# Segment attention: 128-wide products as plain float32 matmuls, and the linear memory read by key-query feature products

## What was changed

The four kinds of 128 x 128 products of the stage are made by one matmul each, whose operands are float32 tensors as they are: `qT`, `kT`, `v` and `probT` are no longer kept as two parts. The bank of a projection is free after ACT's copy alone. The memory is not formed any more: PE multiplies the key features of the first segment with the query features of the second (`lin_ps`), DVE multiplies with the reciprocals of the denominators (`linear`), and PE multiplies with `v`. With that the transposes of `sk`, the division of the transposed features and of the memory, and POOL's division of the query features go. `zq` is now made from `zf`, a tensor of its own, so the denominators are still the two-part product of before. The projections, the denominators, the transposes of the probabilities and all other stages stay as they are. The core of the diff:

```diff
         lin_ps = psum("lin")
         den_ps = psum("den")
         am_ps = [lin_ps, den_ps]
...
@@ POOL
-            def split_sq(g, par):
-                pool.wait_ge(sig_done, 4 * g + 2)
-                alone(pool, lone["pool"])
-                hi, lo = sqp[par]
-                pool.tensor_copy(hi[:, :, :], sq[:, :, :]).then_inc(sq_hi, 1)
-                pool.wait_ge(sq_hi, g + 1)
-                pool.tensor_tensor(lo[:, :, :], sq[:, :, :], hi[:, :, :].bitcast(F32),
-                                   ALU.subtract).then_inc(sq_ready, 1)
...
@@ ACT
-                        if not (isinstance(gc, int) and gc == 0):
-                            act.wait_ge(zq_ready if kind == Q else skt_done, gc)
...
                         act.activation(r3(e[:, j], P), half, ACT.Exp)
-                        act.activation(r3((sq if kind == Q else sk)[:, j], P), half, ACT.Relu)
-                    act.activation(dst, src[:, :], ACT.Copy).then_inc(hi_done, 1)
+                        act.activation(r3((sq if kind == Q else sk)[:, j], P), half, ACT.Relu).then_inc(half_done, 1)
+                    act.activation(dst, src[:, :], ACT.Copy).then_inc(emptied, 1)
...
-                act.wait_ge(skt_done, g + 1)
-                act.activation(skp[0][:, :, :], r3(ad_ps[0][:, :], P), ACT.Copy).then_inc(skt_hi, 1)
...
-                    act.activation(probT[0][:, h], s_ps[h][:, :], ACT.Copy).then_inc(pt_hi, 1)
-                for h in range(2):
-                    act.wait_ge(mem_done, 2 * g + h + 1)
-                    act.activation(mem[0][:, h], mem_ps[h][:, 0:256], ACT.Copy).then_inc(mem_hi, 1)
+                    act.activation(probT[:, h], s_ps[h][:, :], ACT.Copy).then_inc(pt_ready, 1)
...
@@ DVE
-                dve.wait_ge(skt_hi, g + 1)
-                dve.tensor_tensor(skp[1][:, :, :], r3(ad_ps[0][:, :], P), skp[0][:, :, :].bitcast(F32),
-                                  ALU.subtract).then_inc(sk_ready, 1)
+                dve.wait_ge(den_done, g + 1)
                 for h in range(2):
+                    of_head = slice(h * 256, (h + 1) * 256)
+                    dve.reciprocal(rec[:, of_head], den_ps[:, of_head]).then_inc(rec_done, 1)
                     dve.wait_ge(exp_done, 2 * g + h + 1)
                     dve.reciprocal(rr[:, h, :], rs[:, h, :]).then_inc(rr_done, 1)
+                dve.wait_ge(rec_done, 2 * g + 2)
+                dve.tensor_tensor(linear[:, :], lin_ps[:, :], rec[:, :], ALU.mult).then_inc(lin_ready, 1)
                 if nxt:
-                    project(g + 1, Q)
-                    project(g + 1, K, (0,))
-                for h in range(2):
-                    dve.wait_ge(pt_hi, 2 * g + h + 1)
-                    dve.tensor_tensor(probT[1][:, h], s_ps[h][:, :], probT[0][:, h].bitcast(F32),
-                                      ALU.subtract).then_inc(pt_ready, 1)
...
+                    sigma(g + 1, Q)
+                    sigma(g + 1, K)
                 for h in range(2):
                     dve.wait_ge(am_done, 2 * g + h + 1)
-                    dve.reciprocal(rec[:, :], mem_ps[h][:, 256:512]).then_inc(rec_done, 1)
-                    dve.wait_ge(rec_done, 2 * g + h + 1)
-                    dve.tensor_tensor(amr[:, :], mem_ps[h][:, 0:256], rec[:, :],
-                                      ALU.mult).then_inc(amr_done, 1)
-                    dve.wait_ge(amr_done, 2 * g + h + 1)
                     dve.wait_ge(ad_read, 2 * g + h + 1)
...
-                if nxt:
-                    project(g + 1, V)
...
@@ PE
-                        pe.wait_ge(freed, f - 1)
+                        pe.wait_ge(emptied, f - 1)
...
-                        mm = mm3(pe, s_ps[h][:, tok], both(qT, slice(None), h, tok),
-                                 both(kT, slice(None), h, tok))
+                        mm = pe.matmul(s_ps[h][:, tok], qT[:, h, tok], kT[:, h, tok], start=True, stop=True)
...
                 if not start:
-                    pe.wait_ge(ad_read, 2 * g - 1)
+                    pe.wait_ge(att_done, 2 * g)
                 for h in range(2):
                     for b in range(2):
-                        i = 2 * h + b
-                        mm = pe.transpose(ad_ps[0][:, i * P:(i + 1) * P], sk[:, h, b * P:(b + 1) * P], ident[:, :])
-                mm.then_inc(skt_done, 1)
+                        at = slice(b * P, (b + 1) * P)
+                        mm = pe.matmul(lin_ps[:, of_pair(h, b)], sk[:, h, at], sq[:, h, at], start=True, stop=True)
+                mm.then_inc(lin_done, 1)
...
-                pe.wait_ge(sk_ready, g + 1)
-                for h in range(2):
-                    for b in range(2):
-                        mm = mm3(pe, mem_ps[h][:, b * P:(b + 1) * P], both(skp, slice(None), 2 * h + b),
-                                 both(v, slice(None), 2 * b, slice(h * P, (h + 1) * P)))
-                    mm.then_inc(mem_done, 1)
...
-                        mm = mm3(pe, ad_ps[h][:, tok], both(v, slice(None), t, slice(h * P, (h + 1) * P)),
-                                 both(probT, slice(None), h, tok))
+                        mm = pe.matmul(ad_ps[h][:, tok], v[:, t, h * P:(h + 1) * P], probT[:, h, tok],
+                                       start=True, stop=True)
...
-                pe.wait_ge(sq_ready, g + 1)
+                pe.wait_ge(lin_ready, g + 1)
                 for h in range(2):
-                    pe.wait_ge(mem_ready, 2 * g + h + 1)
                     for b in range(2):
-                        mm = mm3(pe, mem_ps[h][:, b * P:(b + 1) * P],
-                                 both(mem, slice(None), h, slice(b * P, (b + 1) * P)),
-                                 both(sqp[c % 2], slice(None), h, slice(b * P, (b + 1) * P)))
+                        mm = pe.matmul(am_ps[h][:, b * P:(b + 1) * P], v[:, 2 * b, h * P:(h + 1) * P],
+                                       linear[:, of_pair(h, b)], start=True, stop=True)
                     mm.then_inc(am_done, 1)
```

More of the change, by code:

```diff
@@ L226, in segment_attention @@
         sk = sb("sk", [P, 2, 256])
-        sqp = [parts(f"sq{i}", [P, 2, 256]) for i in range(2)]
-        skp = parts("skt", [P, 4, P])
         zsum = sb("zsum", [P, 2, 2])
         z = sb("z", [P, 2, 2])
+        zf = sb("zf", [P, 2, 256])
         zq = parts("zq", [P, 2, 256])
         prob = sb("prob", [P, 2, CT, P])
-        probT = parts("probT", [P, 2, CT * P])
+        probT = sb("probT", [P, 2, CT * P])
         mx = sb("mx", [P, 2, CT])
@@ L297, in fill, with is_start @@
             return 6 * chunk + kind + j
+        def is_start(g):
+            return isinstance(g, int) and g == 0
         def over_steps(eng, step):
@@ L359, in step @@
                 if c == 0:
-                    if not (isinstance(g, int) and g == 0):
+                    if not is_start(g):
                         pool.wait_ge(att_done, 2 * g)
@@ L527, in _, with sigma @@
                               ALU.add).then_inc(gate_ready, 1)
[L529 removed]
+            def sigma(gc, kind, halves=(0, 1)):
                 for j in halves:
[L531 to L541 removed]
+                    s = sq if kind == Q else sk
+                    dve.wait_ge(half_done, 4 * gc + kind + j + 1)
+                    dve.scalar_tensor_tensor(out=s[:, j], in0=e[:, j], scalar=1.0, in1=s[:, j],
+                                             op0=ALU.min, op1=ALU.add).then_inc(sig_done, 1)
                 if kind == K and halves[-1] == 1:
@@ L548, in project @@
                     dve.wait_ge(zsum_done, gc + 1)
-                    if not (isinstance(gc, int) and gc == 0):
+                    if not is_start(gc):
                         dve.wait_ge(zq_done, gc)
                     dve.tensor_scalar(z[:, :, :], zsum[:, :, :], 1.0 / P, None, ALU.add).then_inc(z_ready, 1)
-            for kind in (Q, K, V):
-                project(0, kind)
+            for kind in (Q, K):
+                sigma(0, kind)
             def step(g, c, nxt):
@@ L594, in step @@
                     dve.wait_ge(ad_read, 2 * g + h + 1)
                     half = seg(att[:, h], 1)
-                    dve.scalar_tensor_tensor(out=half, in0=r3(amr[:, :], P), scalar=gate_p[:, h, 0:1],
-                                             in1=half, op0=ALU.mult, op1=ALU.add).then_inc(att_done, 1)
-                if nxt:
-                    project(g + 1, V)
+                    dve.scalar_tensor_tensor(out=half, in0=r3(am_ps[h][:, 0:256], P),
+                                             scalar=gate_p[:, h, 0:1], in1=half, op0=ALU.mult,
+                                             op1=ALU.add).then_inc(att_done, 1)
@@ L638, in step @@
             def step(g, c, nxt, p_next):
-                start = isinstance(g, int) and g == 0
-                pe.wait_ge(freed, fill(g, V, 0))
+                start = is_start(g)
+                pe.wait_ge(emptied, fill(g, K, 1) + 1)
                 if not start:
@@ L676, in step @@
                     mm.then_inc(pt_done, 1)
-                pe.wait_ge(sk_ready, g + 1)
```

(6 more changed lines are left out.)

75 lines of the change are left out of this document (25 added, 50 removed).

## What the kernel has to compute

```python
for each segment (qq, kk, vv of one head, 128 x 128 each):
    sigma_q = elu(qq) + 1
    scores  = where(causal_mask, qq @ kk.T / sqrt(128), -inf)
    att_dot = softmax(scores) @ vv
    att_mem = sigma_q @ mem / (sigma_q @ z)
    sigma_k = elu(kk) + 1
    delta   = vv - sigma_k @ mem / (sigma_k @ z)
    mem     = mem + sigma_k.T @ delta
    z       = z + sigma_k.sum(over tokens)
    att     = beta * att_mem + (1 - beta) * att_dot
```

## Baseline

| | |
|---|---|
| runs of the kernel before | 2146.24, 2149.23, 2150.07 us; median 2149.23 |
| span of the profiled execution, first to last instruction | 2146.4 us (no time of its own stands beside it) |
| PE / PEld busy | 1954.3 us (91%) / 1645.5 us (77%) |
| DVE / ACT / POOL busy | 1424.7 / 1006.0 / 571.2 us |
| mean granted TensorE clock | 0.959 of full |

### One profiled run, no edit

The page is one execution under the profiler, slowest core; times in us unless marked ns, Lnnn a source line. Parts: engine busy times, 40 slices in busy tenths (PEclk is TensorE's granted clock), DMA queues, the critical chain, the costliest instruction groups (busy, mean ns, idle before and its releaser), DMA issues. The chain is left out here.

```text
span 2146.4 us, 34006 instructions
## 1 busy us (share of the span) xinstructions
PE 1954.3 (91%) x11470; PEld 1645.5 (77%) x11470; DVE 1424.7 (66%) x3420; ACT 1006.0 (47%) x2390; POOL 571.2 (27%) x510
## 2 busy tenths in 40 slices
PE   4999999999999999979995699999999999936886
PEld 3999999999999999858884477777777777724664
DVE  6566666666666666566654567676667676664885
ACT  3454545454545454453333344444444444454763
POOL 0232323232323232200000133333333333202432
PEclk9999999999999999879997699999999999977998
DMA  4101010101010101034421200000000000020000
GB/s 178 50 21 50 20 49 20 49 20 49 20 49 20 49 20 59 20 128 158 149 89 41 81 23 20 2 20 22 2 20 2 22 20 0 1 98 1 21 25 35
DMA packets 33412, 92.25 MB, mean 43 GB/s; under 512 B 3024, under 2 KB 4688, under 8 KB 31568
## 3 DMA queue, kind: packets, MB, share of 16 engines
q1 hardware_dynamic: 33360, 91.58, 11.8%
HBM read 66.41 MB, written 25.17 MB: 43 GB/s over the span
## 5 line engine op out<-in xcount | busy, mean ns | idle before, releaser
L1307 POOL TENSOR_TENSOR head_raw<-head_raw,x_rr 128x512 f32<-128x512 f32 x128 | 133.4, 1042 | 307.5 <-DVE x_rr L1390 307.5
L1340 ACT ACTIVATE head_raw<-head_raw,x_nb 128x256 f32<-128x256 f32 x256 | 128.5, 503 | 96.1 <-DVE x_nb L1410 96.1
L48 PE MATMUL a_bank<-a_wv_hi,xT_hi 128*128 128x256 f32 x512 | 144.5, 282 | 0.0
L49 PE MATMUL a_bank<-a_wv_lo,xT_hi 128*128 128x256 f32 x512 | 142.8, 279 | 0.0
L50 PE MATMUL a_bank<-a_wv_hi,xT_lo 128*128 128x256 f32 x512 | 142.7, 279 | 0.0
L365 POOL TENSOR_TENSOR a_prob<-a_prob,a_rr 128x512 f32<-128x512 f32 x64 | 67.3, 1073 | 259.1 <-DVE a_rr L573 259.1
L1405 DVE CUSTOM_DVE_ANT_0 head_raw<-x_s,t_mask 128x256 f32<-128x256 f32 x256 | 98.5, 422 | 51.2 <-PE x_s L50 44.7
L452 ACT ACTIVATE a_e<-a_bank 128x256 f32<-128x256 f32 x128 | 49.2, 384 | 176.3 <-PE a_bank L50 173.1
L472 ACT ACTIVATE a_prob<-a_prob,a_nb 128x128 f32<-128x128 f32 x256 | 99.3, 391 | 68.9 <-DVE a_nb L566 68.9
L535 DVE TENSOR_TENSOR a_kT_lo<-a_bank,a_kT_hi 128x512 fp32r<-128x512 f32 x64 | 44.3, 692 | 128.9 <-ACT a_kT_hi L454 128.9
L454 ACT ACTIVATE a_v_hi<-a_bank 128x512 fp32r<-128x512 f32 x64 | 38.3, 598 | 174.1 <-PE a_bank L50 174.1
(11 more groups left out here) (327 smaller groups left out, 6710.0 us busy)
## 6 DMA issues: line engine op xcount, KB each, us to landing
attT<-a_att SPq DMA_DIRECT2D x32, 512.0 KB, 2.6
head_raw<-attT SPq DMA_DIRECT2D x16, 1024.0 KB, 6.8
head_raw<-in_xw SPq DMA_DIRECT2D x8, 1024.0 KB, 4.8
X<-in_x SPq DMA_DIRECT2D x4, 1024.0 KB, 8.5
raw_q<-in_wq SPq DMA_DIRECT2D x8, 512.0 KB, 3.7
raw_k<-in_wk SPq DMA_DIRECT2D x8, 512.0 KB, 4.5
raw_v<-in_wv SPq DMA_DIRECT2D x8, 512.0 KB, 5.4
X<-in_wo SPq DMA_DIRECT2D x1, 4096.0 KB, 13.6
```

The costliest lines, as they stand in the source:

```text
L48: pe.matmul(out, lh, rh, start=first, stop=False)
L49: pe.matmul(out, lh, rl, start=False, stop=False)
L1307: pool.tensor_tensor(prob[:, t], prob[:, t], rr[:, t, :].unsqueeze(2).to_broadcast([P, 2, KEYS]), ALU.mult).then_inc(p_ready, 1)
L1340: ins = act.activation(prob[:, t, h, :], prob[:, t, h, :], ACT.Exp, bias=nb[:, t, h:h + 1], scale=X_SCALE, accum_out=rs[:, t, h:h + 1])
```

## A guess before measuring

PE's stream of matmuls was taken to bound the attention stage. Terms of 96.4 (steps), 5 (stalls) and 10.4 (last step) sum to 111.8 us off the 2146.4 span, 2034.6; plus 2.8 for the median, 2037 us, range 2029 to 2056.

## Measured

The edit saved 5.2% of the run time.

| | before | after |
|---|---|---|
| median | 2148.4 us (2146.24 to 2150.07, 4 runs) | 2036.72 us (2034.64 to 2038.59, 4 runs) |
| profiled execution: span | 2146.4 | 2036.7 (its own time 2038.59) |
| PE / PEld busy | 1954.3 / 1645.5 | 1851.3 / 1547.8 |
| DVE / ACT / POOL busy | 1424.7 / 1006.0 / 571.2 | 1176.5 / 968.2 / 507.5 |

The ratio is 0.9483, with a 95% interval of 0.9470 to 0.9497: 111.7 us less. Two later jobs had the changed kernel again, at 2034.83 and 2032.88 us; their ratios to the kernel before are 0.9474 and 0.9470.

What follows compares the result with a forecast made beforehand.

Steps and rivals of the forecast that it cites:

- The price of a record and of a product: On PE at 128 columns: 0.111 us a record, two records or 0.22 us a plain float32 product.
- Per step, 28 records, period 23.50: PE in each attention step: 76 records become 48, 3.11 us less, period 23.5 us; 96.4 us over 31 periods.
- The seven stalls, 5 us: PE's 0.75 us stalls in seven steps after a change of weights are covered: 5 us gained, worst 0, best 5.3.
- The last step, 14.5 us: Attention's last step, without projections as cover: from first score to last addition 14.5 us instead of 24.85.
- The term of 10.4: The last step's part of the sum: 10.4 us less than its 24.85.
- The rest, 0 with 4 us either way: Start of the stage and all other stages, same instructions: 0 change, 4 us either way for low-clock stretches.
- The margins: Slack before PE needs others' results: 2.8 us for the probabilities' transposes, about 1 after weight changes; 5 for the denominators.
- the first rival: Late reciprocals on DVE delay POOL's scaling and PE's transposes: 1 us lost in each step, 2068 us; chance 8%.
- The price of a wait: PE waiting 1 us in each of 31 steps loses 31 us; slower only with over 3.5 us a step.
- the slower side: Changed kernel slower than before, only by four passes or PE waits over 3.5 us in each step; chance 0.04.
- Four passes at the price of four records: Rival for the 128-wide plain products: each costs four times 0.111 us, 69 us more over 31 steps, 2206 us; chance 3%.

Runs made afterwards that it cites:

- the sums first: The changed kernel with DVE's two short reciprocals of the row sums ahead of the two long ones: 2032.57 us, beside 2034.83 of the changed kernel.

## Afterwards

### Why the prediction came out as it did

The forecast was 2037 us, and the sum 111.8; measured were 2036.72 and 111.7. That the two sums agree so closely is in part luck: the sum was reckoned on the span, and there the two profiled executions differ by 109.7, with 100.3 instead of 101.4 in the steps, 10.0 instead of 10.4 in the last one, and 0.6 lost elsewhere. By its steps:

- *The price of a record and of a product* (0.111, two for each product): right, in the trace and by doubling the scores (0.223 a product).
- *Per step, 28 records, period 23.50:* the period is 23.546, stalls included. An ordinary step is 3.06 shorter, not 3.11, which makes 94.9 us instead of 96.4; over 28 records that is 0.109 each, so the spacing measured in this kernel was the one to use. No load was left in the open; 0.05 a step is all that any change between the two kinds of matmul can cost.
- *The seven stalls, 5 us:* gone altogether, 5.4 us. The mechanism held, but the cover is only 0.2 us. That the release by DVE matters is shown; the part of ACT's copy was not tried by itself.
- *The last step, 14.5 us:* 14.82 in the profiled execution, and 13.52 and 14.1 in two others, depending on how soon the clock comes back. The term of 10.4 measured 10.0, but by two steps that missed and nearly cancel, which is luck. POOL was ready sooner, so the values began 9.0 us into the step and not at 10.4. And behind head 1's transposes stood the values of both heads, 16 records in 3.4 us, not those of head 1 alone, 8 in 1.7, since PE transposes both heads before it multiplies either.
- *The rest, 0 with 4 us either way:* 0.4 behind the stage in the pair compared, and 1212 to 1216 over three executions of the changed kernel.
- *The margins* were a step that missed: that of the transposes is 3.9, not 2.8 (two more reciprocals cost nothing in an ordinary step). It had no effect on the sum of the 31 steps, only on the first rival's chance.
- *The price of a wait* missed as well. The prediction counted 1 us for 1 us and put the turn to slower at over 3.5 us a step. With waits of 3.2 us a step as a mean the kernel was 2.6% slower than before, since the clock fell behind 29 of 31. At the 1 us of the first rival the price holds nearly (1.2 for each of seven), but its waits could have been longer. So the slower side was nearer than forecast, by long waits in each step and not by four passes at full price.
- *Four passes at the price of four records* did not come true. At 256 and 512 columns the passes do show, and there the sign turns, as the two kernels with plain projections show.

### What to carry to other kernels

Three divided matmuls against one plain float32 matmul is a question of width: look up what a record of either kind costs at that width in a trace that has both, and compare 3 with 2 records. Here the plain one wins at 128 columns and loses at 256. Where PE is the bound, check that the work of the other engines stays hidden behind PE's: waits of 3.2 and 3.9 us a step as a mean cost 5.3 and 6.3, 1.6 times their length. Before an operation is moved ahead in a queue, ask for both chains that pass that engine: moved out of the way of the first, it can stand in the way of the second.

### What was not expected of the hardware

Waits of PE of about 1 us in seven steps, with two more reciprocals, cost little more than their length: 8.6 us for seven, 1.2 each. The waits of 2.85 and 3.3 us shown above were followed by 5 to 6 us at a granted clock of 0.50, but one of 2.82 us in the same kernel was not, and what tells them apart stays open. In the last step with the sums first, waits of 2.15 and 0.88 us stood close together, and the 16 records behind them took 3.39 us, twice their 1.78 at full clock.

A DVE operation on 128x4 took 2.10 us instead of 0.17 beside a long one of POOL, and in these seven steps the exponentials started 1.9 us later.

Executions of the very same kernel differed in the last step (0.213 or 0.111 us for its last eight records) and by up to 4 us in the stages behind.
